# Three small transfers move from SyncE's queue to ScalarE's in the start of a fused attention and experts kernel

**Profile.** One profiled execution on the slowest core, in us unless ns is written; L12 is line 12 of the kernel. 1 busy time (PEld: TensorE's weight loads), 2 busy tenths in 40 slices (PEclk: granted clock), 3 DMA queues, 4 the chain that ended last, 5 costly groups with the idle time before them and its releaser, 6 DMA issues.

```text
span 283.1 us, 5399 instructions; the slowest of 8 cores (282.0 to 283.1 us)
## 1 busy us (share of the span) xinstructions
PE 271.5 (96%) x1993; PEld 185.1 (65%) x1993; DVE 211.5 (75%) x568; ACT 186.3 (66%) x370; POOL 121.8 (43%) x132
## 2 busy tenths in 40 slices
PE   8989989999999999999999999999999889999993
PEld 2477956666766666765765676675455689888872
DVE  6379999998888978987987998895010265657995
ACT  1357305665776666866776567685999748988870
POOL 7295579525903921940760491150330060002451
PEclk9999999999999999999999999999999979999997
DMA  5346839712007006004301500300320000072001
GB/s 143 93 107 122 170 84 189 139 34 81 2 9 203 2 0 197 17 5 129 87 0 41 173 2 1 86 0 2 84 76 0 2 0 0 5 198 100 1 2 37
DMA packets 8837, 18.56 MB, mean 66 GB/s; under 512 B 1791, under 2 KB 4576, under 8 KB 8810
## 3 DMA queue, kind: packets, MB, share of 16 engines
q1 hardware_dynamic: 8810, 18.21, 25.3%
HBM read 11.07 MB, written 2.18 MB: 47 GB/s over the span
## 4 chain that ended last, share of the span: by engine, by line
PE 83%; DVE 9%; ACT 3%; issue 3%; POOL 0%; DVEq 0%; ACTq 0%; POOLq 0%
PE ps_s L521 20%; PE ps_y L602 17%; PE ps_a L569 12%; PE ps_m L569 5%; DVE max_x L1091 4%; PE ps_m L774 3%; PE ps_a L707 3%; PE ps_a L708 2%; PE ps_a L711 2%; PE ps_s L659 2%; PE ps_s L740 2%; PE ps_s L738 2%; PE ps_a L575 2%; PE ps_s L737 2%; ACT probs L922 1%
## 5 line engine op out<-in xcount | busy, mean ns | idle before, releaser
L1091 DVE TENSOR_REDUCE max_x<-ps_a 128x1 f32<-128x400 f32 (+1 forms) x188 | 98.0, 565 | 10.2 <-PE ps_a L569 10.1
L922 ACT ACTIVATE probs<-ps_s 128x512 f32<-128x512 f32 x154 | 80.7, 611 | 26.2 <-PE ps_s L521 25.7
L521 PE MATMUL ps_s<-q,kx 128*128 128x512 f32 x223 | 92.2, 427 | 0.1
L569 PE MATMUL ps_a<-kx,q 128*128 128x400 f32 (+1 forms) x188 | 68.0, 375 | 3.0 <-issue 1.9
L521 PEld LDWEIGHTS ps_s<-q,kx 128*128 128x128 f32 x223 | 41.1, 188 | 23.9 <-ACT probs L922 11.2
L1390 POOL TENSOR_SCALAR q<-q_rows,head_mask 128x512 fp32r<-128x512 f32 (+1 forms) x32 | 47.1, 1489 | 6.7 <-DMA q_rows<-q_parts 6.7
L569 PEld LDWEIGHTS ps_a<-kx,q 128*128 128x128 f32 x188 | 35.6, 190 | 11.8 <-issue 4.0
L1091 DVE TENSOR_REDUCE max_x<-ps_m 128x1 f32<-128x400 f32 (+1 forms) x68 | 38.4, 565 | 6.4 <-PE ps_m L569 6.4
L922 ACT ACTIVATE k_parts<-ps_s 128x512 f32<-128x512 f32 x69 | 36.5, 616 | 9.4 <-PE ps_s L521 9.2
L1401 POOL TENSOR_SCALAR_AFFINE_SELECT probs<-probs 128x512 f32<-128x512 f32 x11 | 7.0, 639 | 70.3 <-ACT probs L922 70.3
L602 PE MATMUL ps_y<-probs,v 128*9 128x256 f32 (+1 forms) x576 | 37.1, 380 | 0.1
(11 more groups left out here) (213 smaller groups left out, 434.6 us busy)
## 6 DMA issues: line engine op xcount, KB each, us to landing
ctx_in<-in_ffn_w SPq DMA_DIRECT2D x8, 512.0 KB, 4.2
kx<-k_rows SPq DMA_DIRECT2D x12, 232.1 KB, 3.5
kx<-k_parts SPq DMA_DIRECT2D x9, 232.1 KB, 4.5
k_rows<-up_lo SPq DMA_DIRECT2D x3, 512.0 KB, 9.2
q_rows<-q_parts SPq DMA_DIRECT2D x21, 64.0 KB, 2.6
q<-gate_rows SPq DMA_DIRECT2D x2, 512.0 KB, 6.4
probs<-gate_rows SPq DMA_DIRECT2D x2, 512.0 KB, 8.0
q<-shift_t SPq DMA_DIRECT2D x8, 64.0 KB
```

The source lines that it names most:

```text
L521: pe.matmul(out, chunk, rows, start=True, stop=True).then_inc(scores_ready, 1)
L569: mm = pe.matmul(out[:, 0:width], q_n[:, i, CROSS, qt * P:(qt + 1) * P], kx[:, g, k0:k0 + width], start=True, stop=True)
L922: act.activation(out, score_banks[score_bank(number)].rearrange("p (i n) -> p i n", n=width), ACT.Exp, scale=SCALE).then_inc(exp_done, 1)
L1091: nc.vector.tensor_reduce(out, src, AX_X, ALU.max).then_inc(unit_reduced, 1)
```

**Old kernel.**

- time, three runs: median 289.0 us (286.16, 289.0, 313.5)
- the profiled execution, its own time: 284.85 us
- its span, slowest core / all cores: 283.1 us / 282.0 to 283.1 us
- TensorE matmul busy: 271.5 us (96%)
- VectorE busy: 211.5 us (75%)
- ScalarE busy: 186.3 us (66%)
- GpSimd busy: 121.8 us (43%)
- mean granted TensorE clock of the cores: 0.989 to 1.000

**Reference program.**

```python
def xattn(x, cross_input, ...):            # B 2 a core, T 256, TC 1601, C 128, CC 64, H 16, D 8
    q, k, v = _heads(x @ Wq + bq), _heads(x @ Wk + bk), _heads(x @ Wv + bv)
    att = where(causal, einsum('bhqd,bhkd->bhqk', q, k) * scale, -inf)
    y = einsum('bhqk,bhkd->bhqd', softmax(att), v)
    qc = _heads(x @ Wcq + bcq)
    kc = _heads(cross_input @ Wck + bck)
    vc = _heads(cross_input @ Wcv + bcv)
    attc = einsum('bhqd,bhkd->bhqk', qc, kc) * scale
    y = y + einsum('bhqk,bhkd->bhqd', softmax(attc), vc)
    return merge_heads(y) @ Wp + bp

x = x + tanh(g_xattn[0]) * xattn(layernorm(x), ctx_512, ...)
x = x + tanh(g_ffn[0]) * ffn(layernorm(x), ...)   # router, top 2 of 8 experts, silu, 128 -> 512 -> 128
return x
```

**Patch.** The three transfers that bring the cross rows of the first group into `q_rows` are no longer issued by SyncE but by ScalarE, between its evictions of the second and the third key block, with the same two waits. SyncE goes from the loads of the inputs straight to the first keys.

```diff
@@ -433,9 +433,6 @@
             sp.dma_start(fb[:, :], w["fb"]).then_inc(fb_in, DMA)
             sp.wait_ge(ctx_zeroed, 1)
             sp.dma_start(ctx_of[1][0:CK, :], ctx_t[1]).then_inc(ctx_loaded[1], DMA)
-            sp.wait_ge(q_rows_zeroed, 1)
-            sp.wait_ge(cq_lo, 1)
-            load_query_rows(0, slice(CROSS, CROSS + 1), cross_rows_in)
             sp.wait_ge(ck_hi, HALF // 512)
             load_keys(0, slice(T, T + HALF), first_keys_in)
             sp.wait_ge(ck_hi, NCK)
@@ -1016,6 +1013,12 @@
                            bias=bias[:, 2:3]).then_inc(cq_hi, 1)
             for n in range(NCK):
                 ck(n, (s_bank + a_bank)[n])
+                if n == 1:
+                    act.wait_ge(q_rows_zeroed, 1)
+                    act.wait_ge(cq_lo, 1)
+                    for a, part in enumerate(QUERY_PARTS):
+                        act.dma_start(q_rows[a:P:4, CROSS, :].bitcast(F32), q_parts[0:GROUP * D, 0, part, CROSS, :].bitcast(F32)
+                                      ).then_inc(cross_rows_in, DMA)
             qk(a_bank[2])
             act.wait_ge(wb_in, DMA)
             act.activation(gate[:, :], gate_in, ACT.Tanh).then_inc(gate_set, 1)
```

**After the run.** Change in run time: +0.91%.

The kernel after takes 288.54 us (median of 4 runs, 287.46 to 289.77), the kernel before 287.58 us (median of 4). The ratio of after to before is 1.0091, 95% interval 1.0066 to 1.0116: slower by some 2.6 us by that ratio. One run of before, at 313.5 us with a lower clock on some cores, is in the median and not in the ratio.

A forecast was written before the change was run, and what follows sets the result against it. TensorE, busy 96%, bounds the end; the change acts only in the start. Reductions 0.2 us earlier and perhaps 0.2 us from shorter waits give -0.2 to -0.4 us of 285; expected 286.8 us, between 284.4 and 289.6, within 2% at 0.92.

The forecast's parts named there:

- the rows in 2.08 us: Start, VectorE: after the third eviction it subtracts until about 17.5 us, then spreads the rows to about 19.6 us.
- 1.83 us of issuing less 0.26 and 0.37 us of idling: Start, ScalarE: issuing some 1.8 us, less its earlier idling, makes its own evictions end about 1.3 us later.
- 1.8 said: Start, ScalarE: some 1.8 us spent issuing between its second and third key eviction.
- the keys went out as soon as the second block was evicted: Start, SyncE: issue of the first keys moves from 15.48 to about 14.2 us.
- TensorE's idle stretch ahead of the first unit: Start: 1.22 us before; first score unit could start at about 18.2 instead of 19.35 us, 1.1 us mostly not kept.
- GpSimd's spread of its queries: Second group: ends near 38.5 instead of 37.80 us; should just fit before the first reduction, at 39.13 us before.
- 0.7 said: GpSimd's chain: the own rows are issued some 0.7 us later than 19.26 us.
- The strongest rival: ScalarE's transfers cost or land later, GpSimd's late spread stalls second group: about 1.5 us more, 288.5 us; no separate chance.

**Why the prediction was wrong.**

**Main cause.** VectorE's four instructions that spread the cross rows over the heads take 2.08 us before and 3.55 to 4.35 us after, because the change moves them by 0.3 to 0.9 us against GpSimd's work, and so into a fill (`memset`) of 1.68 us and, in the cores hit hardest, one of 0.98 us behind that. In core 3 of either kernel the four start 1.19 us later and GpSimd's subtractions, which stand ahead of the fills, 0.67 us later, so that the four begin 0.05 us behind the first subtraction and not 0.47 us ahead of it. With one wait added to the kernel after, so that GpSimd begins those fills only when the spread is done, the spread took 2.08 us again and the time was 1.0016 times that of the kernel before (interval 0.9994 to 1.0038), against 1.0091 with the change as it is. In the kernel before, the same 1.68 us fill moved into the spread made it 3.55 us.

**The step that failed.** The prediction let VectorE spread "the rows in 2.08 us", as before, and came to a start of VectorE's reductions at 19.6 us, 0.2 us earlier than before, and to 0.2 to 0.4 us less for the kernel; it took some 2.6 us more. Cores start up to 0.7 us apart; in two that start together, core 3 of either kernel, the spread took 4.33 us against 2.08, and the reductions started at 21.51 us against 19.15 us. The duration was carried over as if it belonged to the instruction; it belonged to the moment. Not held up, such an instruction takes 0.35 us; beside GpSimd's subtraction 0.8 us, beside its fill 1.81 us. The spread of the kernel before already had such parts in it: its 2.08 us are 0.35 + 0.35 + 0.82 + 0.81, less overlaps, and with GpSimd held back altogether until the spread was done, the four took 1.14 us.

The Trainium skill, page SBUF — State Buffer, section "Who interferes with whom", says that GpSimd and a VectorE instruction in a two-port mode exclude each other for a whole instruction, and names `tensor_scalar` among those that can be in one. The traces agree: each held instruction ended about 0.15 us after GpSimd's did. That the spread runs in such a mode is inferred from this. The reductions, which the same section says never contend on this chip, show it too: 0.565 us each in the mean before and 0.567 us after, whatever GpSimd did.

**The rows' landing.** The prediction had the spread waiting only for VectorE's own subtractions, until about 17.5 us in a core that starts 0.7 us later than those compared here. Its own figures give less: 1.83 us of issuing less 0.26 and 0.37 us of idling is 1.2 us and not 1.3, and the last subtraction, which ended at 15.86 us, would then end near 17.1 us, here 16.4 us. VectorE was in fact free at 16.34 us (core 7) and waited 0.88 us for the rows, until 17.2 us: a wait that the prediction left out. With the keys held back until the rows had landed, they were there by 16.1 us, and the transfers landed 1.9 us after their issue in the median and not 2.8; so the keys beside them cost them about 1.1 us. That run took 1.0110 times the time before: the keys came late there, TensorE idled some 2.5 us and its clock fell in five of eight cores. The Trainium skill, page DMA: Bandwidth & Descriptors, section "Issuing engines are not separate DMA queues", says that transfers of all issuers interleave on the same 16 engines; that run agrees, with its 1.1 us. By itself this delay costs little: it uses up the 1.01 us for which VectorE waited for TensorE's first unit before. That slack can be spent once. The longer spread alone (the fill moved in the kernel before) cost 0.20%, the later rows alone (the fills held back in the kernel after) 0.16%, within its interval of nothing; together they make 0.91%.

**What was right.** ScalarE issued for 1.91 us (1.8 said), the keys went out as soon as the second block was evicted, TensorE's idle stretch ahead of the first unit shrank (1.22 to 0.88 us), and the second group of heads did not wait for GpSimd's spread of its queries. GpSimd's subtractions ended 0.67 us later, but the own rows behind them were issued only 0.2 us later (0.7 said; 18.69 against 18.46 us in core 3), since SyncE had been busy with the keys until then before, and its spread for the second group even started 0.4 us earlier (29.37 against 29.73 us in core 3). None of it decides the time, since VectorE's reductions start later.

**The slower side.** The strongest rival gave 288.5 us, near the 288.54 measured, by ScalarE's transfers landing late and the second group's first unit waiting for GpSimd. The first half happened in that they landed late, though by the keys beside them; the second did not: GpSimd was done at 35.50 us there, over 6 us before that group's first reduction at 41.98 us. That the number fits is chance.

**What stays open.** While VectorE is held up it reduces nothing, TensorE's banks stay full, and TensorE idled 2.0 us in five cores. Two of these then ran at 1.2 instead of 2.4 GHz for some 3 us, and came to the last step of the first group's maxima at 41.9 us against 40.6 us in cores with the same spread and no fall. How much of the 2.6 us this is in the slowest core was not isolated. The median over the cores rose by 2.0 us, between the 1.5 us by which the reductions started later in the cores hit least and the 2.4 us in the others. Which core is the slowest also hangs on a second place: near 230 us the clock fell to half in three cores of the profiled execution of either kernel; in core 0 of after it was 0.50 from 230 to 236 us. That core took 285.5 us, though its clock had not fallen in the start; core 4, with the same start and no fall near 230 us, took 283.2 us. Whether the change makes these later falls longer was not tested.

**What to carry to other kernels.**

A duration read from a trace holds for what the neighbours did at that moment. Before moving a short VectorE instruction between SBUF tiles, lay its new place beside GpSimd's rows, and ask which long GpSimd instruction starts in it; here one wait, which puts two fills that nobody needs soon behind the spread, was worth 2.1 us of the changed kernel's time. When two delays are each covered by the same slack, add them before taking the slack off.

**What the runs showed of the hardware.**

A fill by GpSimd, which reads nothing, holds a VectorE `tensor_scalar` up as fully as a subtraction does: 1.81 us instead of 0.35. GpSimd hardly pays: the fill takes 1.65 us alone and 1.67 to 1.78 us in the collision. The outcome also hangs on a quarter of a microsecond: in three cores of after the spread began 0.16 us ahead of GpSimd's first subtraction and took 3.55 us, in four 0.02 to 0.09 us behind it and took 4.28 to 4.35 us, and in the last one 0.47 us behind it and took 3.91 us. TensorE's granted clock fell to half after 2.0 us of idling in two of the five cores of after that idled so long (core 3, with 2.02 us, kept its clock), and in the run with the keys held back, where every core idled some 2.5 us, in five of eight.
